# Edge stages of a two-layer graph network: the scratch banks of TensorE shared differently

**Trace summary.** The page is one execution under the profiler, slowest core; times in us unless marked ns, Lnnn a source line. Parts: engine busy times, 40 slices in busy tenths (PEclk is TensorE's granted clock), DMA queues, the critical chain, the costliest instruction groups (busy, mean ns, idle before and its releaser), DMA issues. The chain is left out here.

```text
span 7434.0 us, 106240 instructions
## 1 busy us (share of the span) xinstructions
PE 4836.5 (65%) x22087; PEld 3505.2 (47%) x22088; DVE 4468.5 (60%) x16092; ACT 2411.3 (32%) x5002; POOL 3683.1 (50%) x3771
## 2 busy tenths in 40 slices
PE   6576777777775588766566666666666225699950
PEld 5354555555553355445434334333343124699940
DVE  5576776776767667645566666666666644333333
ACT  4333333333332144323333333233232334232310
POOL 0777777777773100011177777777777026100036
PEclk8555555555555799878777777777777655899975
DMA  4222222222223421134344444444434553222236
GB/s 131 65 58 59 59 58 59 58 59 59 58 59 86 123 73 69 62 113 148 106 108 107 108 108 107 108 107 108 108 107 108 155 177 130 68 69 68 68 120 193
DMA packets 509954, 704.93 MB, mean 95 GB/s; under 512 B 118788, under 2 KB 388549, under 8 KB 509541
## 3 DMA queue, kind: packets, MB, share of 16 engines
q0 software_dynamic: 152560, 385.59, 20.1%
q1 hardware_dynamic: 345309, 307.17, 13.3%
q10 hardware_dynamic: 11776, 9.46, 0.4%
HBM read 547.90 MB, written 153.98 MB: 94 GB/s over the span
## 5 line engine op out<-in xcount | busy, mean ns | idle before, releaser
L687 POOL DMA_INDIRECT ea_rows<-a_table,ea_src_now x1664 | 1588.7, 955 | 650.5 <-issue 495.5
L687 POOL DMA_INDIRECT eb_rows<-b_table,eb_src_now x1664 | 1586.2, 953 | 565.5 <-issue 470.7
L934 PE MATMUL bank<-ea_msg,ea_hot 128*128 128x136 f32 x3328 | 1135.9, 497 | 86.0 <-DVE ea_msg L811 83.9
L934 PE MATMUL bank<-eb_rows,eb_hot 128*128 128x257 f32 x3328 | 1066.9, 457 | 83.5 <-DVE eb_hot L815 82.2
L934 PEld LDWEIGHTS bank<-ea_msg,ea_hot 128*128 128x128 f32 x3328 | 881.2, 330 | 207.0 <-issue 104.2
L833 DVE TENSOR_TENSOR b_sums<-b_sums,bank 128x257 f32 x1664 | 704.2, 423 | 246.1 <-PE bank L934 177.0
L833 DVE TENSOR_TENSOR a_sums<-a_sums,bank 128x136 f32 x1664 | 491.0, 295 | 390.8 <-PE bank L934 340.3
L934 PEld LDWEIGHTS bank<-eb_rows,eb_hot 128*128 128x128 f32 x3328 | 583.9, 213 | 270.2 <-issue 111.1
L2236 POOL DMA_INDIRECT co_y<-y_rows,co_place x196 | 191.8, 978 | 871.0 <-DVE co_place L2244 810.5
L815 DVE TENSOR_SCALAR eb_hot<-ramp_row,eb_place,eb_weight 128x128 f32<-128x128 f32 x1664 | 578.3, 370 | 22.7 <-ACT eb_weight L857 22.7
L1542 POOL TENSOR_TENSOR x_hp<-x_hp,hp_b_out 128x1792 f32<-128x1792 f32 x14 | 55.4, 3955 | 1042.8 <-DMA x_hp<-x 1042.8
(11 more groups left out here) (492 smaller groups left out, 8254.3 us busy)
## 6 DMA issues: line engine op xcount, KB each, us to landing
ea_rows<-a_table,ea_src_now POOLq DMA_INDIRECT x1664
eb_rows<-b_table,eb_src_now POOLq DMA_INDIRECT x1664
ex_xs<-routed SPq DMA_DIRECT2D x204, 128.0 KB, 2.0
y_rows<-ex_y SPq DMA_DIRECT2D x204, 128.0 KB, 1.7
swt<-st_swt SPq DMA_DIRECT2D x14, 1792.0 KB, 6.5
hp_swt<-swt SPq DMA_DIRECT2D x14, 1792.0 KB, 11.8
b_table<-hp_rows SPq DMA_DIRECT2D x14, 903.0 KB, 6.2
hf_h<-b_table SPq DMA_DIRECT2D x14, 903.0 KB
```

The lines of the kernel that those rows point to most:

```text
L687: nc.gpsimd.indirect_dma_start(rows[:, p, s, :], None, table, bass.IndirectOffsetOnAxis(ap=src_now[:, p, s:s + 1], axis=0)).then_inc(gathe ...
L934: nc.tensor.matmul(ring[k % Q][:, 0:width], hot[:, k // Q % 2, k % Q, :], rhs, start=True, stop=True).then_inc(summed, 1)
```

**Starting point.**

| | us |
|---|---|
| time, median of 3 | 7445.99 |
| the profiled execution | 7435.86 |
| its span | 7434.0 |
| PE busy | 4836.5 |
| DVE busy | 4468.5 |
| POOL busy | 3683.1 |
| first and last reduce of `ea` (L732), x52 | 234.5 and 2295.1 |
| first and last reduce of `eb` (L732), x52 | 3735.6 and 5777.1 |
| `eb`: idle of DVE before `z` (L736) until "issue", x25 | 142.9 |
| `eb`: idle of DVE before `z` (L736) until the gathered rows' DMA, x25 | 78.0 |
| granted TensorE clock, 1500 to 2000 us (`ea`) and 4500 to 5000 us (`eb`) | 0.50 and 0.77 |

**Task.**

```python
# layer 0: attention with 4 heads of 32 columns
e = leaky_relu(a_src[src] + a_dst[dst], 0.2)
e = exp(e - segment_max(e, dst)[dst])
alpha = e / (segment_sum(e, dst)[dst] + 1e-16)
out = segment_sum(h[src] * alpha[:, :, None], dst)
# layer 1: one head of 256 columns
scores = h[src] @ a_s + h[dst] @ a_t
ex = exp(scores - segment_max(scores, dst)[dst])
agg = segment_sum(h[src] * (ex / segment_sum(ex, dst)[dst])[:, None], dst)
```

**Modification.** The two spread banks become one; scores and scans share one bank; and in the stage with four heads each two steps of a quad share a bank of the ring, half a bank's columns apart, so that the four steps take two banks. The stage with one head keeps a bank for each step. `together` is 2 or 1 accordingly, and the waits follow it: the add of a step waits for the product of the last step of its bank, and the product of a step for the add of the last step of the bank four steps before. `spread` now waits for ScalarE's read of the spread quad just before (`away_made`), with an increment of `passed_pe` as an instruction of its own.

```diff
--- before.py
+++ after.py
@@ -627,9 +627,10 @@
         hot_made, msg_made, msg_w_made, summed, added = (sem(s) for s in ("hot_made", "msg_made", "msg_w_made", "summed", "added"))
         set_up, away_made, parts_made, dst_summed = (sem(s) for s in ("set_up", "away_made", "parts_made", "dst_summed"))
 
-        spread_bank = [c.bank[0], c.bank[1]]
-        s_bank, t_bank = c.bank[2], c.bank[3]
-        ring = c.bank[4:8]
+        spread_bank = c.bank[0]
+        s_bank = t_bank = c.bank[1]
+        together = 2 if multi else 1
+        ring = [c.bank[4 + s // together][:, s % together * width:(s % together + 1) * width] for s in range(Q)]
         w_cols = t_bank[:, 0:2 * HS]
 
 
@@ -829,8 +830,8 @@
                                 k = q * Q + s
                                 n = node_tile[k % TL]
                                 dve.wait_ge(added, 1 + g * G + k) if k else dve.wait_ge(rescaled, 1 + g + 1)
-                                dve.wait_ge(summed, 1 + g * G + k + 1)
-                                v.tensor_tensor(acc[:, bass.ds(n * width, width)], acc[:, bass.ds(n * width, width)], ring[s][:, 0:width], ALU.add).then_inc(added, 1)
+                                dve.wait_ge(summed, 1 + g * G + k + together - k % together)
+                                v.tensor_tensor(acc[:, bass.ds(n * width, width)], acc[:, bass.ds(n * width, width)], ring[s], ALU.add).then_inc(added, 1)
                                 if q + 2 < G // Q:
                                     prepare(q + 2, s)
 
@@ -841,7 +842,7 @@
                 def node_one_hots(g, q):
 
                     act.wait_ge(place_spread, g * (G // Q) + q + 1)
-                    nc.scalar.activation(away[:, q % 2, :], spread_bank[q % 2][:, :], ACT.Abs, bias=c.minus_ramp[:, 0:1]).then_inc(away_made, 1)
+                    nc.scalar.activation(away[:, q % 2, :], spread_bank[:, :], ACT.Abs, bias=c.minus_ramp[:, 0:1]).then_inc(away_made, 1)
                     act.wait_ge(away_made, g * (G // Q) + q + 1)
                     nc.scalar.activation(node_of[:, q % 2, :], away[:, q % 2, :], ACT.Relu, bias=c.ones[:, 0:1], scale=-1.0).then_inc(node_of_made, 1)
 
@@ -877,8 +878,10 @@
 
                 def spread(g, q, p):
 
-                    pe.wait_ge(node_of_made, 1 + g * (G // Q) + max(q - 1, 0))
-                    nc.tensor.matmul(spread_bank[q % 2][:, :], c.ones_bf[0:1, :], place_row[:, p, q * Q * P:(q + 1) * Q * P], start=True, stop=True).then_inc(place_spread, 1)
+                    if not (isinstance(g, int) and g == 0 and q == 0):
+                        pe.wait_ge(away_made, g * (G // Q) + q)
+                        pe.sem_inc(passed_pe, 1)
+                    nc.tensor.matmul(spread_bank[:, :], c.ones_bf[0:1, :], place_row[:, p, q * Q * P:(q + 1) * Q * P], start=True, stop=True).then_inc(place_spread, 1)
 
                 def score(g, q, s, p, n):
 
@@ -927,11 +930,11 @@
                                 pe.wait_ge(msg_made, g * (G // Q) + k // Q + 1)
                                 pe.wait_ge(msg_w_made, g * (G // Q) + k // Q + 1)
                         if k >= Q:
-                            pe.wait_ge(added, 1 + g * G + k - Q + 1)
+                            pe.wait_ge(added, 1 + g * G + k - k % together - Q + together)
                         else:
                             pe.wait_ge(added, 1 + g * G)
                         rhs = msg[:, k // Q % 2, k % Q, :] if multi else rows[:, p, k, 0:width]
-                        nc.tensor.matmul(ring[k % Q][:, 0:width], hot[:, k // Q % 2, k % Q, :], rhs, start=True, stop=True).then_inc(summed, 1)
+                        nc.tensor.matmul(ring[k % Q], hot[:, k // Q % 2, k % Q, :], rhs, start=True, stop=True).then_inc(summed, 1)
                         if more:
                             if k % Q == 0:
                                 spread(g + 1, k // Q, 1 - p)
```

**Forecast.** The prediction took the four-head stage to be bound by two equally paced loops, GpSimd's gathers and VectorE with TensorE. It summed 7446 + 17 + 16 + 4 = 7483 us and predicted 7480, 8 times in 10 within 7450 to 7530.

**Outcome.** Change in run time: +0.91%.

The kernel after takes 7514.16 us (median of 4, 7513.4 to 7515.5) beside 7446.11 us before (median of 4, 7442.69 to 7450.76). The ratio is 1.0091, 95% interval 1.0074 to 1.0109: slower by 68 us. The profiled executions of the two, 7435.86 and 7514.20 us, lie 78 us apart, since that of the kernel before was 10 us faster than its median; so what is added up from the two traces has to come to some 78 us. The granted clock from 1500 to 2000 us, in the four-head stage, is 0.50 in both.

What follows compares the result with a forecast made beforehand.

Steps and rivals of the forecast that it cites:

- Two loops at the same pace: Four-head stage: GpSimd's gathers take 40.3 us a group, VectorE and TensorE 40.4; a longer loop there shows in full.
- The one-head stage: There z waited about 4 us a group; what the single spread bank adds stays under that.
- The end of a group: Four-head stage: the last two adds both follow the last product, 0.33 us more for each of 52 groups, 17 us.
- The stall at the first bank of each quad: Four-head stage: next quad's first product waits for a second add, 0.05 us for each of six quads, 16 us.
- The extra increment: Increment before each spread in the four-head stage, mostly hidden behind the running product: 4 us.
- The later wait of spread: Spread's wait for ScalarE's read costs nothing, as ScalarE has read the bank some 2 us before.
- The other side: Last add and stalls hide behind VectorE's 2.8 us loop turn and TensorE's queue: 7448 us; chance within 0.2%: 0.27.
- The sum: Whole kernel: 7446 + 17 + 16 + 4 = 7483 us, with 7480 us predicted.

**Why the prediction was right on the whole, and where its steps missed.**

**Main cause.** The change made the loop of VectorE and TensorE in the four-head edge stage 1.55 us a group longer (40.40 to 41.95 us, 52 groups), in a stage where that loop had no slack: 79 us between the two traced executions (7435.86 and 7514.20 us), 68 us between the medians (7446.11 and 7514.16 us). The pairing of the ring did it: with the ring alone put back the kernel ran at 0.9999 of the time before. Its two coarser waits, with every bank kept apart, gave a ratio of 1.0064, some 48 of the 68 us, and 1.20 of the 1.55 us a group. The rest comes from the single spread bank's wait and increment, which cost nothing until the paired waits had brought them onto the path. Sharing a bank as such cost nothing that shows: with the pairing kept and only the two spread banks and their old wait back, the ratio was 1.0064 again.

**Two loops at the same pace, so that a longer one shows in full.** Right. Before, gathers ran without a gap over 0.3 us at 40.3 us a group, and VectorE's loop took 40.4 us without waiting for them. After, GpSimd itself waited for products, up to 3.2 us at a time.

**The one-head stage hides what is added.** Right: its group took 40.03 us before and 39.97 after. The trace has a check of it that nobody planned. After the change VectorE's idle time at each second group's loop turn fell there from some 2.8 to 0.15 us, and its idle time ahead of `z`, until "issue" and until the gathered rows' DMA, grew from 142.9 + 78.0 to 150.8 + 144.5 us. What VectorE gained, 25 times 2.6 us, it only waited longer.

**The end of a group: 17 us predicted.** Right in kind, a quarter too small. Two adds follow the last product where one did. I took 0.33 us, an add's busy time and little more; the second add also waits for the signal of the first, and the pair takes 0.74 us where the one took 0.30. That is 0.43 us a group, 22 us.

**The stall at the first bank of each quad: 16 us predicted.** This step failed in its place and its size. The step held that each quad's first product would now wait for the second add of the quad before, with 0.08 us to spare, and put a stall of 0.05 us on six quads. I read that margin from one quad in full swing, the fifth of its group. That quad lost 0.02 us and the three others without a tile load nothing: the margin held. The loss was in the first quad, which I hadn't looked at: 0.56 us a group, 29 us. No scores stand between its products, so they follow each other at about 0.45 us instead of 0.67, and the fifth, which could start 2.80 us behind the first, now waits for the second add, done at 3.15 us. It takes both waits. VectorE's wait alone left the first quad at 3.40 us, TensorE's alone too, and the pair of them made it 3.96.

**The extra increment, "mostly hidden behind the running product": 4 us predicted.** This missed. With the increment alone taken out, the group was 0.28 us shorter, 15 us in all, and the ratio fell from 1.0091 to 1.0072, a step that the intervals leave open. It isn't the product behind it that suffers but the 1.10 us load of node tiles that comes next in the same queue. Before, the queue ran ahead and the load was done while earlier products ran. Once the fifth product had to wait, the load stood behind it, and each instruction between the two added to the path: the load started 0.25 us behind that product with the whole change, 0.11 without the increment and 0.00 with the two spread banks and their old wait back, and the score followed the load's end by 0.27 us in all three. The coarser waits alone exposed 0.09 and 0.06 us of it in the two quads, the whole change 0.34 and 0.20. With the ring unpaired the same increment cost nothing that shows (ratio 0.9999).

**The later wait of spread, "costs nothing".** True of the waiting itself: ScalarE has read the bank some 2 us before the next spread, as the step said. But the wait brings an instruction that works out its number, and with the ring paired this one too stands ahead of a load: 0.11 us in one quad a group, 6 us, which the times don't resolve and the trace shows.

**The other side.** The forecast's rival, that everything hides and the time stays at 7448 us, fell: VectorE's idle at the loop turn comes behind its last add and moved with it (2.8 us before, 2.9 after), so it hid nothing.

**The sum.** 34 to 37 us forecast, 68 measured, about twice as much and near the upper end of the range given. The direction and the stage were reasoned out; that the time still fell into the range owes to the range's width, since more than half of the loss came from places where no term of the sum had put it. Added up per group from the trace: 0.56 + 0.34 + 0.20 + 0.43 = 1.53 us, x 52 = 80 us of trace. The terms missed were a first quad that differs from the others, and a load that lost its cover.

**Why pairing brings coarser waits at all.** The runs show only their price. The Trainium skill, "PSUM — Partial Sum Buffer", section "PSUM bank collisions raise a hardware error", says that the accesses of two engines to the same bank and the same quarter of the partitions must not overlap in time, even at different columns, and so that one guards a bank, not an address. No run here let two engines meet in a bank, so none shows it. By that rule the pair's second product has to be done before the first add may read, which is the wait of VectorE above.

**What to carry to other kernels.**

When buffers are merged, price the waits, not the memory: list for each signal when it came and when it was needed, and do so for the first and the last round as well as for one in full swing: here the first had less work between its steps. Two coarser waits can close a circle and cost more together than apart (here 1.20 us a group against 0.80 and 0.03), so test them together and apart. And when a queue that ran ahead gets a wait, look at the slow things behind it in the same queue, register loads above all: they lose their cover, and from there on an instruction that was free counts.

**What the runs showed of the hardware that I had not expected.**

- A load of 16 numbers from SBUF into TensorE's registers takes 1.10 us (1,102 to 1,116 ns over 50 loads); a load of four, ahead of the first group, 0.33 to 0.35 us (the first of the eight 0.52), and one of a single number on VectorE's queue 0.31 us. So the time does not grow evenly with the count. The Trainium skill, "DMA: Bandwidth & Descriptors", section "Latency and other measured facts", has a floor of some 600 ns for such a load; the 0.31 and 0.33 us here are below it, and the measurement decides.
- One semaphore increment in TensorE's queue takes about 0.15 us of it, though its own record is 0.05 us long: with it taken out, the two quads with a tile load were 0.14 and 0.15 us shorter, and the load started that much earlier. The instruction that works out a wait's number takes 0.11 us of the queue, with a record of 0.03 us.
- VectorE's idle time at the loop turn of the one-head stage fell from about 2.8 to 0.15 us, with its code there unchanged. In the same execution the DMA queue that brings instructions moved 1.32 MB instead of 2.34, and from 3700 to 5900 us, the stage with one head, 0.04 MB instead of 1.08. All kernels with VectorE's coarser wait had the 1.32 MB, those without it 2.34. The Trainium skill, "Runtime: NRT & Kernel Launch", section "Instruction fetch mechanics", says that a taken branch to a target outside the resident window stalls until the target is fetched. The bytes agree with that, but no run varied where the code lies by itself, so it stays argued.
